# Waiting for a bias transposition at its users, and asking for row tiles ahead of weights, in a one-core transformer kernel

### What is the reference?

```python
x = x + _L0_xattn_ref(_layernorm(x), ctx, ...)   # 8 experts 128 -> 512 -> 128, relu, biases b1 and b2, best 2 by ctx
x = x + _L0_ffn_ref(_layernorm(x), ...)          # 8 experts, gelu, no biases, best 2, and 2 shared experts for all tokens
x = x + _L1_xattn_ref(_layernorm(x), ctx, ...)   # attention
x = x + _L1_ffn_ref(_layernorm(x), ...)          # 8 experts, relu, biases, best 2, at most 1024 tokens for an expert
...                                              # attention, small dense layer, attention
x = x + _L3_ffn_ref(_layernorm(x), ...)          # 32 experts, gated, best 4 (another stage function)
```

### What does the change do?

The two transpositions count on a semaphore of their own, `b2_turned`. The setup stage ends without a wait for them; SP waits for them at the start of each mixture stage that has biases (m0 and m3). In SP's loop over blocks the row tile b + 6 is now asked for ahead of the weights, and the weights are asked for in the iteration of an expert's last block instead of its first.

```diff
@@ setup_phase
-        loaded = k.counter("loaded", 6, 16)
+        loaded = k.counter("loaded", 4, 16)
...
             for by_column, by_row in turned_bias:
                 sp.dma_start(by_row.rearrange("(e d) -> e d", d=D), by_column.rearrange("d e -> e d"),
-                             allow_slow_non_contiguous=True).then_inc(loaded.sem, 16)
+                             allow_slow_non_contiguous=True).then_inc(k.b2_turned.sem, 16)
...
-            sp.wait_ge(loaded.sem, loaded.done(5))
+            sp.wait_ge(loaded.sem, loaded.done(3))
@@ moe_phase, SP's program
+            if bias:
+                sp.wait_ge(k.b2_turned.sem, k.b2_turned.done(1))
...
             for b in range(blocks):
-                n = b // many + RAW
-                if b % many == 0 and n < loads:
-                    fetch_weights(n)
                 if b + ROWS_IN < blocks:
                     fetch_rows(b + ROWS_IN)
+                n = b // many + RAW
+                if b % many == many - 1 and n < loads:
+                    fetch_weights(n)
@@ network
+        k.b2_turned = k.counter("b2_turned", 2, 16, slots=0)
```

### Where does the old version spend its time?

One profiled execution on the slowest core, in us unless ns is written; L12 is line 12 of the kernel. 1 busy time (PEld: TensorE's weight loads), 2 busy tenths in 40 slices (PEclk: granted clock), 3 DMA queues, 4 the chain that ended last, 5 costly groups with the idle time before them and its releaser, 6 DMA issues. The chain is left out here.

```text
span 2573.7 us, 40348 instructions
## 1 busy us (share of the span) xinstructions
PE 1649.9 (64%) x10632; PEld 1444.2 (56%) x10632; DVE 1451.7 (56%) x4004; ACT 1027.7 (40%) x2155; POOL 846.1 (33%) x990
## 2 busy tenths in 40 slices
PE   2029925999428886307945999449999356078870
PEld 2029924889417665306834999328888335067760
DVE  3302275522468888401247888668787765077765
ACT  0014414723127675102314777326666123056650
POOL 1455524845220000272421000010000047757771
PEclk9999956999759999558976999659999579588885
DMA  6528722157412221112223432012221011156645
GB/s 191 226 73 233 205 71 80 43 167 213 125 54 83 85 88 34 58 54 69 79 85 87 114 95 68 2 54 83 76 80 42 1 62 54 53 166 180 181 142 171
DMA packets 195285, 259.32 MB, mean 101 GB/s; under 512 B 36992, under 2 KB 148480, under 8 KB 193952
## 3 DMA queue, kind: packets, MB, share of 16 engines
q1 hardware_dynamic: 171744, 208.00, 28.2%
q0 software_dynamic: 23360, 49.20, 5.3%
HBM read 163.12 MB, written 93.97 MB: 100 GB/s over the span
## 5 line engine op out<-in xcount | busy, mean ns | idle before, releaser
L1804 PE MATMUL a_pso<-Y,select 128*128 128x128 f32 x3072 | 414.1, 280 | 4.2 <-ACT Y L1898 3.0
L554 POOL DMA_INDIRECT in_rows<-Y,sent_to x320 | 332.8, 1040 | 234.9 <-issue 99.2
L1804 PEld LDWEIGHTS a_pso<-Y,select 128*128 128x128 f32 x3072 | 381.0, 193 | 22.9 <-ACT Y L1898 10.3
L939 POOL DMA_INDIRECT out_rows<-m_yr,ids x220 | 212.7, 967 | 260.0 <-DVE ids L1123 210.4
L1739 POOL COPY select<-a_vx 128x64 f32<-128x64 f32 x192 | 45.3, 237 | 729.2 <-PE a_pso L1804 707.1
L1066 ACT ACTIVATE m_hf<-m_psu,m_b 128x256 f32<-128x256 f32 x284 | 116.9, 471 | 382.9 <-PE m_psu L1008 382.8
L1008 PE MATMUL m_psu<-m_xt,m_raw 128*128 128x256 f32 x880 | 218.9, 394 | 1.8 <-DVE m_xt L1112 1.2
L1021 PEld LDWEIGHTS m_psy<-m_raw,m_hf 128*128 128x128 f32 x1760 | 216.1, 194 | 5.9
L1021 PE MATMUL m_psy<-m_raw,m_hf 128*128 128x128 f32 x1760 | 216.0, 277 | 0.0
L1783 PE MATMUL a_pss<-a_ring,a_stat 128*128 128x512 f32 x384 | 177.8, 478 | 58.3 <-DMA a_stat<-stat_rows 37.7
L1269 POOL DMA_INDIRECT out_rows<-m_yr,ids x190 | 190.0, 1000 | 76.2 <-issue 48.8
(11 more groups left out here) (258 smaller groups left out, 3588.9 us busy)
## 6 DMA issues: line engine op xcount, KB each, us to landing
select<-in_rows SPq DMA_DIRECT2D x205, 136.0 KB
m_raw<-in_L0f_w SPq DMA_DIRECT2D x41, 512.0 KB, 3.6
m_raw<-in_L0x_w SPq DMA_DIRECT2D x39, 512.0 KB
m_raw<-in_L3f_w SPq DMA_DIRECT2D x99, 192.0 KB
a_ring<-mov_rows SPq DMA_DIRECT2D x576, 32.0 KB
a_stat<-stat_rows SPq DMA_DIRECT2D x72, 256.0 KB, 4.2
in_rows<-xn SPq DMA_DIRECT2D x7, 2448.0 KB, 31.8
n_got<-out_rows SPq DMA_DIRECT2D x24, 512.0 KB, 4.0
```

The lines of the kernel that those rows point to most:

```text
L554: pool.indirect_dma_start(k.in_rows[:], bass.IndirectOffsetOnAxis(ap=k.sent_to[:, j, i:i + 1], axis=0), rows[:, i], None).then_inc(sem, 16)
L939: pool.indirect_dma_start(k.out_rows[:], bass.IndirectOffsetOnAxis(ap=k.ids[:, n:n + 1], axis=0), yr[:, b % OUT, i], None).then_inc(y_out[ ...
L1804: last = pe.matmul(pso[j % 2][:, D * o:D * o + D], window, prob[:, j % 2, g, D * (h % 4):D * (h % 4) + D], start=r == 0, stop=r == OCT - 1)
```

### What were the times without the change?

| | |
|---|---|
| median of 3 timed runs | 2580.78 us (2580.1 to 2581.92) |
| profiled execution, its own time | 2575.46 us |
| span of its trace, first to last instruction | 2573.7 us |
| granted TensorE clock, mean over the span | 0.831 of full speed |
| TensorE busy | 1649.9 us, 64% of the span |
| VectorE busy | 1451.7 us, 56% |

### Did it help?

The edit saved 1.2% of the run time.

The changed kernel takes 2549.07 us (median of 4 runs, 2546.33 to 2550.68) against 2580.44 us in the same comparison: ratio 0.9881, 95% interval [0.9867, 0.9895]. The medians differ by 31.4 us; the interval stands for 27.1 to 34.3. The forecast was 2554.0, a gain of 26.8, in a range of 2549 to 2559.

What follows compares the result with a forecast made beforehand. No engine bounds the whole kernel (TensorE busy 64%, VectorE 56%), so each edit was judged in its stage: m3 26.8, m0 and m1 0, setup 0, taken from the median 2580.78 to 2554.0 us, range 2549 to 2559.

Steps and rivals of the forecast that it cites:

- m3, 26.8 us: Block stage m3: row tiles no longer queue behind weight loads, so three gaps with their low clock vanish, 26.8 us.
- the nine blocks: m3, outputs of block 3 to block 12: 60.35 us before, 33.59 at m0's 3.732 us per block.
- Tile 10 behind load 5: m3: tile 10, queued behind load 5, lands at 1191 and is wanted at 1200, leaving 9 us.
- The clock's share: m3: slower products behind each gap cost 2.5 us beyond idle time, 7.5 over three gaps.
- The rival that only the idle 18.1 us come back: m3: the clock dips elsewhere, so only 18.1 us are gained, giving 2562.7 us; chance 0.07.
- m0 and m1, 0: Block stages m0 and m1: the earlier row tile gains 0, since TensorE has no idle time there.
- Setup, 0: Setup stage: SP's barrier comes 4.3 us earlier, but m0's first send still waits for the clearing; gain 0.
- the mechanism named: Setup and m0: clearing transfers stand behind the transpositions on SP's queue, so the earlier barrier only lengthens GpSimd's wait.
- Slower by a falling clock: m3: the clock falls in one 120 us stretch, 3.4 us more per block; twenty blocks give 2622; chance 0.02.
- the sum: Whole kernel: m3, m0 with m1, and setup together gain 26.8 + 0 + 0 = 26.8 us.
- the setup rival: Setup: the clearing also comes 4.3 us earlier, total gain 31.1, giving 2549.7 us; chance 0.09.
- the start of m0 as fixed at 89.4: m0: the first send, at 89.41 us behind the clearing's landing, was to stay near 89 us.

Runs made afterwards that it cites:

- The run with short gaps: Changed kernel with m3's load put back into an expert's first block, tile still ahead of load: 2558.70 us, ratio 0.9926 against the kernel before.
- two runs of parts: Against the kernel before: m3's loop alone changed, 2551.22 us (0.9903); changed setup and load in an expert's last block, old order, 2551.57 us (0.9899).
- the repeat: The changed kernel built again, unedited, against the kernel before: 2552.41 us against 2577.86, ratio 0.9902.

### Why was the prediction right?

- **m3, 26.8 us.** Right in place and in size: 33.59 us for the nine blocks was forecast, 33.59 was measured, and in the run of m3's loop alone the time fell by 25.5 us (21.1 to 28.9 by its interval). Tile 10 behind load 5 was given 9 us of slack, and no wait shows there.
- **The clock's share.** The rival that only the idle 18.1 us come back fell: m3 runs at 1.00 from 1175 us on, without a dip. The run with short gaps shows the two parts apart, idle time without a fall in two of three gaps.
- **m0 and m1, 0.** Right, 1.0002 [0.9993, 1.0011].
- **Setup, 0.** Right, 0.9997 [0.9988, 1.0006], and by the mechanism named: the clearing lands when it did. One reading in it was too neat. The clearing doesn't wait for the very end of the transpositions at 46.4: in the kernel before 87 GB/s were moved from 35 to 40 us, and 22 of the 163 packets between 38 and 40 us had 8 KB or more; they can only be the clearing's, since nothing moved from 30 to 35 us (0 GB/s), after `x` had come in. What waits until about 46 us is its full rate.
- **Slower by a falling clock.** Nothing of it: once the clock has risen, it is 1.00 from 1175 to 1290 us, in one stretch.
- **What was too narrow.** The first comparison's 31.4 us lies 4.6 above the sum, its median 0.07 us inside the lower edge of the range. That edge came from the setup rival, which fell, so that this median still lies inside is luck. Four other measurements of m3 without its gaps (two runs of parts, the repeat and the one with eight buffers) gave 25.4 to 26.3, up to 1.4 under the 26.8 that the outputs of m3 give; what takes that is open. Both sides of the first comparison stood apart: the kernel before took 2580.44 there and 2576.77 to 2577.94 later, the changed one 2549.07 and then 2552.41. The prediction took the start of m0 as fixed at 89.4. In nine traces with the transpositions ahead of the clearing the first send lies between 88.99 and 95.4, with no tie to the edits: 89.4 before, 89.0 and 90.6 in two executions of the changed kernel, and 91.0, 95.4, 91.3, 92.0, 92.1 and 91.1 in the other kernels. A late send shifts what follows nearly whole: from it to the first output scatter of m3 the nine traces take 1085.3 to 1088.0 us. A spread of this size is enough for the 4.6 us; that it was the cause in the first comparison is not shown, since only the profiled executions have a trace.

### What carries over to other kernels?

A queue that one engine fills in program order has to be read as a line: ask what stands behind each wait and when its user wants it. A request whose buffer frees late belongs as far back as its own user allows; here its place, or two more buffers for the others, was worth all of the gain, and the order next to it nothing. The order by itself was worth three quarters (19.2 of 25.4 us).

Before an early barrier is counted as a gain, look for what the next consumer waits for besides it. And a small transfer of single elements is dear by where it stands: moved under work that leaves the queue free, the same two transpositions gave 19 us more.

### What was unexpected?

- An issue can take as long as the queue is full: 43.52 us for one transfer of 4 KB behind 17 MB. The same transfer, always right behind the other transposition, took 1.40 us in the kernel with the transpositions in m0, and 5.35 to 5.73 us in the nine traces where both stand behind the two halves of `x`.
- The clock may or may not fall in gaps of nearly one size: 1.00 after gaps of 1.81 and 2.56 us, a slower product (2.60 us in place of 1.89) after one of 2.41 us. After 5.95 to 6.13 us it fell each time.
